# First x tiles and identity sent ahead of the spline inputs, and nine heating groups at the head of TensorE's order, in a transformer layer on eight cores

## The edit

Only two of the order lists change. On SyncE, the loads of the two tiles of x of turn 0 and of the identity move ahead of `points.0.0` and `rows.0.0`; the loads of turn 1's x and all later ones keep their places. On TensorE, nine `heat` steps (27 matmuls, which wait only for the fill of `HEAT`) stand in front of `pace.0.0`. The orders of VectorE, ScalarE and GpSimd are as they were. The rest of TensorE's list is the same, only wrapped anew.

```diff
 ORDER = {
     "sync": """
-        points.0.0 rows.0.0 x.0.0 x.0.1 x.1.0 x.1.1 ident.0.0 wqk.0.0 over.0.0 wqk.0.1 mask.0.0 points.0.1 qk_rows.0.0
+        x.0.0 x.0.1 ident.0.0 points.0.0 rows.0.0 x.1.0 x.1.1 wqk.0.0 over.0.0 wqk.0.1 mask.0.0 points.0.1 qk_rows.0.0
...
     "tensor": """
-        pace.0.0 jumps.0.0 pieces.0.0 turn1.0.0 heat.0.2 qk.0.0 qk.0.1 turn1.1.0 qk.1.0 scores1.0.0 qk.1.1 scores1.0.1
+        heat.0.7 heat.0.9 heat.0.10 heat.0.11 heat.0.12 heat.0.13 heat.0.14 heat.0.15 heat.0.16 pace.0.0 jumps.0.0
+        pieces.0.0 turn1.0.0 heat.0.2 qk.0.0 qk.0.1 turn1.1.0 qk.1.0 scores1.0.0 qk.1.1 scores1.0.1 scores1.0.2
...
```

More of the change, by code:

```diff
@@ L265 @@
     "tensor": """
-        pace.0.0 jumps.0.0 pieces.0.0 turn1.0.0 heat.0.2 qk.0.0 qk.0.1 turn1.1.0 qk.1.0 scores1.0.0 qk.1.1 scores1.0.1
[L267 to L275, removed]
+        heat.0.7 heat.0.9 heat.0.10 heat.0.11 heat.0.12 heat.0.13 heat.0.14 heat.0.15 heat.0.16 pace.0.0 jumps.0.0
+        pieces.0.0 turn1.0.0 heat.0.2 qk.0.0 qk.0.1 turn1.1.0 qk.1.0 scores1.0.0 qk.1.1 scores1.0.1 scores1.0.2
+        jumps.0.1 scores1.0.3 pieces.0.1 scores1.0.4 scores1.0.5 maxima.0.0 scores1.0.6 heat.0.4 heat.0.3 heat.0.8
+        jumps.0.2 pieces.0.2 scores2.0.0 scores2.0.1 v.0.0 scores2.0.2 scores1.0.7 av.0.0 scores1.1.0 maxima.0.1
+        scores2.0.3 jumps.0.3 pieces.0.3 scores1.1.1 scores1.1.2 heat.0.5 scores1.1.3 heat.0.6 scores2.0.4 scores1.1.4
+        maxima.1.0 scores1.1.5 jumps.0.4 pieces.0.4 scores1.1.6 scores1.1.7 v.1.0 scores2.0.5 av.0.1 scores2.0.6
+        scores2.0.7 av.0.2 scores2.1.0 scores2.1.1 heat.0.0 av.0.3 maxima.1.1 scores2.1.2 heat.0.1 scores2.1.3 wo.0.0
+        av.1.0 scores2.1.4 av.1.1 scores2.1.5 scores2.1.6 turn2.0.0 pace.0.1 scores2.1.7 av.1.2 moments.0.0 av.1.3
+        moments.0.1 gate.0.0 up.0.0 wo.1.0 pace.0.2 gate.0.1 gate.0.2 up.0.1 gate.0.3 turn2.1.0 up.0.2 up.0.3
+        moments.1.0 moments.1.1 down.0.0 up.1.0 gate.1.0 gate.1.1 down.0.1 gate.1.2 up.1.1 down.0.2 up.1.2 gate.1.3
+        down.0.3 up.1.3 down.1.0 down.1.1 down.1.2 down.1.3 pace.0.3""",
 }
```

## The program it belongs to

```python
def attn(x, wq, wk, wv, wo):          # x: (16, 256, 256)
    q, k, v = heads(x @ wq.T), heads(x @ wk.T), heads(x @ wv.T)
    scores = einsum('bihd,bjhd->bhij', q, k) * 16 ** -0.5
    scores = where(idx[None, :] - idx[:, None] > 16, -inf, scores)
    return merge(softmax(scores) @ v) @ wo.T

def ffn(h, gate_cp, up_cp, down_cp):
    gate_w, up_w, down_w = (spline_reconstruct(cp, ...) for cp in (gate_cp, up_cp, down_cp))
    return (silu(h @ gate_w.T) * (h @ up_w.T)) @ down_w.T   # einsums in the reference

x = x + attn(layernorm(x), wq, wk, wv, wo)
return x + ffn(layernorm(x), gate_cp, up_cp, down_cp)
```

## Where the time went without the edit

| what | before |
|---|---|
| median of 3 runs (lowest, highest) | 101.34 us (100.99, 102.26) |
| profiled execution, own time / span of the slowest core | 100.55 us / 98.8 us |
| spans of the 8 cores | 97.4 to 98.8 us |
| TensorE matmul, weight load busy | 84.1 us (85%), 63.3 us (64%) |
| VectorE, ScalarE, GpSimd busy | 56.7, 43.8, 52.5 us (57, 44, 53%) |
| chain that ended last, shares | PE 67%, DVE 10%, DMA 7%, ACT 4%, POOL 4%, issue 3%, SyncE queue 3% |

### Profiler output for the unedited kernel

The page is one execution under the profiler, slowest core; times in us unless marked ns, Lnnn a source line. Parts: engine busy times, 40 slices in busy tenths (PEclk is TensorE's granted clock), DMA queues, the critical chain, the costliest instruction groups (busy, mean ns, idle before and its releaser), DMA issues.

```text
span 98.8 us, 1890 instructions; the slowest of 8 cores (97.4 to 98.8 us)
## 1 busy us (share of the span) xinstructions
PE 84.1 (85%) x688; PEld 63.3 (64%) x688; DVE 56.7 (57%) x119; ACT 43.8 (44%) x75; POOL 52.5 (53%) x72
## 2 busy tenths in 40 slices
PE   0008999799989899979998989799998999999990
PEld 0004478577557765546575566467896999999980
DVE  1145693466997536396992755669778731423421
ACT  5001404742152676643018892857744682464200
POOL 7802295960279259799404759770006979653100
PEclk9999999999999999999999999999999999999998
DMA  0969950679930499215599200000000000000122
GB/s 7 251 200 267 179 185 0 224 284 252 330 111 3 44 280 339 87 43 138 168 213 120 31 2 2 0 0 7 0 0 0 0 7 0 0 0 0 56 89 73
DMA packets 7417, 9.86 MB, mean 100 GB/s; under 512 B 720, under 2 KB 5552, under 8 KB 7408
## 3 DMA queue, kind: packets, MB, share of 16 engines
q1 hardware_dynamic: 7408, 9.73, 36.6%
HBM read 4.98 MB, written 0.52 MB: 56 GB/s over the span
## 4 chain that ended last, share of the span: by engine, by line
PE 67%; DVE 10%; DMA 7%; ACT 4%; POOL 4%; issue 3%; SPq 3%; DVEq 0%; POOLq 0%; ACTq 0%
PE banks L836 10%; PE banks L822 8%; PE banks L796 8%; DMA X<-x 5%; PE banks L789 4%; PE banks L788 4%; PE banks L787 4%; PE banks L915 4%; PE banks L917 4%; PE banks L916 4%; PE banks L882 3%; PE banks L780 3%; DVE M L733 3%; PE banks L853 3%; PE banks L857 3%
## 5 line engine op out<-in xcount | busy, mean ns | idle before, releaser
L733 DVE TENSOR_REDUCE M<-banks 128x2 f32<-128x288 f32 (+1 forms) x32 | 16.4, 568 | 7.3 <-PE banks L857 7.3
L572 POOL TENSOR_SCALAR_AFFINE_SELECT P<-P 128x224 f32<-128x224 f32 (+1 forms) x32 | 12.0, 402 | 10.6 <-ACT P L642 10.6
L822 PE MATMUL banks<-TAPS,ROWS 32*128 32x384 f32 (+2 forms) x40 | 10.1, 613 | 7.8 <-DMA X<-x 7.8
L642 ACT ACTIVATE P<-banks 128x800 f32<-128x800 f32 x16 | 13.0, 830 | 6.2 <-PE banks L873 6.2
L561 POOL TENSOR_TENSOR RSTD<-VE,HALF 128x2 f32<-128x2 f32 x4 | 2.8, 695 | 14.8 <-DVE VE L720 14.8
L477 POOL TENSOR_TENSOR IN<-GU,IN 128x512 fp32r<-128x512 f32 x6 | 8.2, 1366 | 4.5 <-ACT IN L594 4.5
L822 PEld LDWEIGHTS banks<-TAPS,ROWS 32*128 32x128 f32 x40 | 3.8, 210 | 10.3 <-DMA X<-x 7.8
L836 PE MATMUL banks<-ZT,WQK 128*128 128x256 f32 x32 | 9.6, 459 | 0.7 <-ACT ZT L594 0.7
L763 DVE TENSOR_TENSOR GU<-GU,banks 128x512 f32<-128x512 f32 x8 | 5.5, 686 | 7.3 <-PE banks L917 3.6
L915 PE MATMUL banks<-Y,WGUh 128*128 128x256 f32 x32 | 9.3, 291 | 0.0
L788 PE MATMUL banks<-WD,IN 128*128 128x256 f32 x32 | 9.0, 281 | 0.0
(11 more groups left out here) (69 smaller groups left out, 181.2 us busy)
## 6 DMA issues: line engine op xcount, KB each, us to landing
QKS<-QK SPq DMA_DIRECT2D x12, 256.0 KB, 3.4
OVERD<-over_down SPq DMA_DIRECT2D x2, 512.0 KB, 6.0
WP<-W SPq DMA_DIRECT2D x8, 128.0 KB, 4.0
TAPS<-points SPq DMA_DIRECT2D x1, 640.0 KB, 7.4
X<-x SPq DMA_DIRECT2D x4, 128.0 KB, 4.6
WQK<-wqk SPq DMA_DIRECT2D x2, 256.0 KB, 5.4
out<-X SPq DMA_DIRECT2D x4, 128.0 KB, 1.7
TAPS<-points SPq DMA_DIRECT2D x1, 384.0 KB, 3.7
```

Of the source, the lines that this page charges most:

```text
L572: i = nc.gpsimd.affine_select(seen, seen, [[0, 2], [1, 128 - first]], ALU.is_ge, 0.0, base=first, channel_multiplier=-1)
L642: nc.scalar.activation(P[:, g % 2, 2 * (n % 2):2 * (n % 2) + 2, :], pair(what, t, n)[:, :, 0:SW], ACT.Exp, scale=SCALE).then_inc(exp_done, 1)
L733: i = nc.vector.tensor_reduce(out=M[:, t, n // HP, it, :, n % HP], in_=pair(what, t, n)[:, :, cols], axis=AX.X, op=ALU.max, negate=True)
L822: i = mm(chunk_bank(what, u), *points_of(u, part), start=True, stop=True)
```

## Timing with the edit

Run time went up by 1.7%.

| | before | after |
|---|---|---|
| median in the comparison (19 runs each) | 101.77 us | 102.85 us |
| lowest, highest | 99.92, 107.32 us | 101.69, 103.77 us |
| ratio after / before, 95% interval | | 1.0173 (1.0131 to 1.0216) |
| profiled execution, own time / span of the slowest core | 100.55 / 98.8 us | 102.85 / 101.0 us |
| spans of the 8 cores | 97.4 to 98.8 us | 97.5 to 101.0 us |

The change made the kernel 1.7% slower. The ratio is taken from undisturbed executions only, so it isn't that of the two medians. I had forecast 100.3 us, with a range up to 101.6.

What follows compares the result with a forecast made beforehand. The prediction took TensorE to set the pace after its start at 7.75 us. Of 2.3 us won at the first projections, about 1.0 was to last: 101.34 - 1.0 = 100.3 us, range 98.9 to 101.6.

Steps and rivals of the forecast that it cites:

- The load order: At the head: points land at 6.2 us instead of 4.53, everything from the statistics on some 0.2 us later.
- The early x: At the head: loading x first gives little, since VectorE's order still puts the taps first.
- The heating: TensorE's head: nine groups end between 7.2 and 8.9 us; faster matmuls after them, about 1 us lasting to the end.
- 1.9 us from the first eight projections: TensorE, projections from 12.41 us: the first eight, taking 3.8 us at half speed, save about 1.9 us.
- 1 us from the spline matmuls: TensorE, ahead of the projections: the spline matmuls, taking 2.93 us, save about 1 us.
- strongest way to the other side: First 20 us: later points or heating until 8.9 us, TensorE back at half speed, first chain 0.6 us later, 101.9 us.
- The cap by GpSimd: Ahead of turn 1's ZT: GpSimd's sum comes no earlier, about 15.5 us, so ZT gains only 0.95 of 2.3 us.

## Review

### Why the prediction was wrong: the first work on TensorE and VectorE needs the spline inputs, and they came later

- **The main cause.** The kernel became 1.7% slower because the points and the rows, which the first steps of VectorE's and TensorE's orders wait for, now stand behind x and the identity. With the new load order alone, and no heating, the kernel took 1.0203 times as long as before (1.0102 to 1.0304), which agrees with the whole change (1.0173, 1.0131 to 1.0216). In the slowest core's trace of the whole change the points land at 9.2 us; VectorE multiplies the taps, fills V, and only then starts the statistics of the x tiles, at 10.77 us instead of 7.73. ScalarE fetches the first projections at 18.52 us instead of 16.23, and in every core of both kernels the end follows that fetch by 82.4 to 82.8 us.
- **The load order, right in direction and far too small.** The prediction estimated the landing of the points at 6.2 us and concluded that everything from the statistics on would be 0.2 us later. They landed at 6.05 to 9.22 us by core, in two cores as early as estimated and in the other six later, and in the slowest core the statistics began 3.0 us later. This is the step that failed first: a term of 0.2 us stood for what alone made the kernel 2.0% slower, about 2 us. It was worked out from the bytes ahead and from a single core. What it missed: with x in the lead, the early rate of the queue is lower. In the slowest core the DMA engines moved, from 2 to 5 us (stretches of 1 us; GB/s is the last number), before:

```profile
2.00:3.00 1.00, 0.00 (x0) 0.00 (x0) 0.00 (x0) 0.08 (x1) 1.00 (x2) 1.00 0.59 103
3.00:4.00 1.00, 0.00 (x0) 0.00 (x0) 0.00 (x0) 0.00 (x0) 1.00 (x1) 1.00 0.98 318
4.00:5.00 1.00, 0.00 (x0) 0.00 (x0) 0.47 (x1) 0.00 (x0) 0.50 (x1) 1.00 0.95 223
```

and after:

```profile
2.00:3.00 1.00, 1.00 (x7) 0.67 (x6) 0.00 (x0) 0.08 (x1) 1.00 (x2) 1.00 0.77 247
3.00:4.00 1.00, 1.00 (x6) 0.68 (x5) 0.00 (x0) 0.00 (x0) 1.00 (x1) 1.00 0.72 59
4.00:5.00 1.00, 1.00 (x9) 0.83 (x8) 0.00 (x0) 0.00 (x0) 0.50 (x1) 1.00 0.28 65
```

  That is 644 KB before and 371 KB after in the same three us (the sums of the rates). By 3 us about 262 KB have been moved, which is the size of x's two tiles, while the points are issued only from 2.17 to 2.87 us. The dip from 3 to 4 us is in every core of the three traces in which x leads, with nine groups, none and 24 (14 to 86 GB/s). In the five traces in which the points lead, 39 of 40 cores moved 217 to 347 GB/s in that stretch; the fortieth, with 98, is also the only one of them in which the points came late (at 9.04 us). So the dip goes with the order. Whether it comes from the size of the leading transfers or only from the later issue of the points, and why some cores stay slow for some us more (without heating, 27, 75 and 140 GB/s from 4 to 7 us in the slowest core), no run settles.
- **The early x bought nothing, as said.** The prediction held that VectorE's order puts the taps ahead of the statistics. The traces bear it out, and TensorE's order holds x back as well: with the points first and x ahead of the rows only, the statistics began at 6.1 to 6.7 us instead of 7.0 to 7.7, but the spline matmuls had to wait for the rows until 8.1 to 9.6 us, and the kernel took 1.0128 times as long (1.0029 to 1.0227). Orders of VectorE and TensorE that use x first were not tried.
- **The heating, the second step that failed.** The prediction counted on 1.9 us from the first eight projections and 1 us from the spline matmuls, of which about 1 us was to last to the end. The heating does bring the engine to full speed: 27 heating matmuls took 4.63 us in the slowest core, less than nine times the 0.85 us that a group takes at half speed, and the eight spline matmuls take 1.56 us instead of 2.93 in four cores. But it ended at 5.7 to 7.1 us by core, and not at 7.2 to 8.9, and then the engine idles: in the slowest core from 5.9 to 10.4 us, for points and rows. The granted clock is 0.50, 1.2 GHz instead of 2.4, from about 11.2 to 18 us, and the first eight projections take 2.7 to 3.8 us by core, against 2.6 to 3.8 before. So the 1.9 us didn't come. The Trainium skill, "TensorE: Matmul & The Clock Gate", section "HAM oscillation — how this bites in real kernels", describes this pattern: while TensorE waits for a DMA its clock is taken back, and the next batch starts at half rate. The trace of the slowest core agrees, with the 4.5 us wait ahead of the fall. Single waits were not always that long: in core 4 of the same execution the engine waited 1.45 us ahead of the spline matmuls and 1.13 us behind them, and the clock fell at about 11.3 us all the same. A fall back to half speed while the engine idles and then runs the 32-row spline matmuls was the prediction's strongest way to the other side, as a loss of 0.6 us; it came together with points that were later still, and the loss was 1.7%, some 1.8 us.
- **Did the heating share in the loss?** With the old load order, the nine groups alone took 1.0057 times as long as before (1.0006 to 1.0107), so they gain nothing on average, and perhaps cost a little, at most 1.1% by the interval: the clock that falls can fall later, over work that ran at full speed before. One core had its first projections fetched at 13.33 us, earliest of its execution, then the clock at 0.50 over the projections of turn 1, and ended last of its execution, at 98.8 us. Beside the late points no cost of the heating can be seen: the load order with it and without it have overlapping intervals.
- **The cap by GpSimd, right.** The prediction said that not all of a faster start would last, as ScalarE needs GpSimd's sum ahead of the second sequence's ZT (its normalised x, turned). In the one core that kept its full clock with the nine groups alone, the fetch came at 13.60 us, ScalarE waited 1.63 us for that sum, ZT came at 17.01 us and the end 83.7 us after the fetch instead of 82.5. With 15 groups and the old load order three cores kept their full clock throughout: the fetch came at 13.65 to 14.05 us and the end 83.9 to 84.0 us after it.

### What to carry to other kernels

When loads share one queue, ask of every engine's first step which inputs it waits for; a load that is moved ahead delays what it passes, and where the first steps of the orders don't use it, as here, that is a loss. Take the landing times from all cores, as the slowest one counts and the spread grew with the delay here. Heating matmuls at the head gained nothing here, nine groups alone 1.0057 times the time before, as the engine then waited for its inputs: look for the wait between them and the work, and for the granted clock over it.

### What the runs showed of the hardware

- At the start the granted clock of the record isn't the speed. In the trace before, it reads 1.00 from 12.4 to 16.2 us, where eight projections take 3.8 us, and the next eight of the same shape take 1.84 right after. The Trainium skill, "TensorE: Matmul & The Clock Gate", Part 1, says that the engine's default state is throttled and that activity releases it; durations agree, the record doesn't show it. The fall that follows a heated stretch is recorded, as 0.50.
- Keeping TensorE busy until its inputs are there (24 groups, with the new load order) went with the full clock over the first eight projections in six of eight cores, 2.03 us for the eight, but the kernel took 1.0415 times as long as before (1.0256 to 1.0574): the spline matmuls began at 10.7 us and later, and in one core, after a later wait of 2.09 us, the clock fell to 0.50 over eight projections, which took 3.42 us instead of about 2.
- One transfer of 384 KB, the points, issued at 2.17 us landed between 6.05 and 9.22 us in the eight cores of one execution; issued first, at 0.80 us, it landed between 4.53 and 5.79 us. Over all traces: behind x and the identity 6.05 to 10.01 us in 24 cores; issued first 4.53 to 6.04 us in 39 cores of 40, and 9.04 us in the fortieth, so a late landing is not quite excluded by leading the queue.
